# A pipelined RWKV mixer: the order of the instruction lists of one step rearranged on every engine

### What does this kernel compute?

```python
mod = (silu(c) @ wmod).reshape(32, 6, 1, 256)          # sa, ca, ga, sb, cb, gb
h = layernorm(x) * (1 + ca) + sa
# mixer, rows of 512 tokens, 4 heads of 64
b_a = x_last - x                                       # token shift
x5 = x[None] + b_a[None] * miu                         # five blends: w, k, v, r, g
w = td_miu + tanh(w_in @ tdA) @ tdB
k = k_in @ Wk.T * exp(minimum(w, 0))
v, r, g = v_in @ Wv.T, r_in @ Wr.T, tanh(g_in @ Wg1) @ Wg2
for t:                                                 # per head
    kv = outer(v_t, k_t)
    y_t = (S + u * kv) @ r_t
    S = S * exp(w_t) + kv
x = x + ga * ((groupnorm(y) * gamma + beta) * g) @ Wo.T
h = layernorm(x) * (1 + cb) + sb
# feed-forward, the part inside the mixer phase
xn = h / sqrt(mean(h * h) + eps) * norm_weight
logits = xn @ router_weight.T + router_bias
probs = softmax(logits)
# then each expert takes its top 1024 tokens, runs its two layers, and scatters back
```

### Which lines change?

No instruction is added to the steady step or taken from it (only semaphore increments that pass a bank over at the pipeline's start and end differ). TensorE runs the sums for the group norm (SS) and level 2 right behind the first two `miu`; the transposes of the finished table rows (XT) stand between tdA and tdB, and the logits (LG) behind K's product. VectorE runs, at the step's end, double 64, then the norm's offset, then the states S, then double 1 and its merge, then the start of the mean square; the table rows move into the next step, behind the blend of K. The softmax's first part stands behind K's product, its last behind level 16. ScalarE and GpSimd follow in the same order.

```diff
...
-tl = Banks(ctx, nc, 6, 2, ["XT0", "XT1", "SS", "LG", "RB0", "RB1", "WO0", "WO1"], "tl")
+tl = Banks(ctx, nc, 6, 2, ["SS", "XT0", "XT1", "LG", "RB0", "RB1", "WO0", "WO1"], "tl")
...
         miu(cur, S_W)
     if cur:
         miu(cur, S_K)
+    if old:
+        lv.wait_drained(pe, old, "Y1")
+        tl.wait_free(pe, old, "SS")
+        for c in range(CT):
+            for k in range(2):
+                last = nc.tensor.matmul(tl.tile("SS")[32 * k:32 * k + 32, 0:TQ], sel[:, c, :],
+                                        ysq[:, c, k * TQ:(k + 1) * TQ], start=(c == 0), stop=(c == CT - 1))
+        tl.fill(last, "SS")
...
+    if mid:
+        need(pe, upd_done, mid, 1)
+        diagonal(mid, "lv2_")
+    if cur:
+        need(pe, x5_done, cur, 2)
+        project_narrow(cur, "tdA", tdA, S_W, 0)
+        miu(cur, S_V)
     if fin:
         need(pe, tok_done, fin)
         for c in range(CT):
@@ -777,14 +794,26 @@
...
-    if old:
-        lv.wait_drained(pe, old, "Y1")
-        tl.wait_free(pe, old, "SS")
...
+    if cur:
+        pj.wait_drained(pe, cur, "tdA")
+        for g in range(2):
+            pj.wait_free(pe, cur, f"tdB{g}")
...
+        for g in range(2):
+            pj.fill(last[g], f"tdB{g}")
+    if mid:
+        need(pe, upd_done, mid, 2)
+        diagonal(mid, "lv4_")
+    if cur:
...
+            project(cur, f"K{c}", Wk, S_K, c * P, (c + 1) * P)
     if fin:
         tl.wait_drained(pe, after(fin), "XT1")
...
-    if mid:
-        need(pe, upd_done, mid, 1)
-        diagonal(mid, "lv2_")
-    if cur:
-        need(pe, x5_done, cur, 2)
...
-    if cur:
-        pj.wait_drained(pe, cur, "tdA")
...
-    if mid:
-        need(pe, upd_done, mid, 2)
-        diagonal(mid, "lv4_")
-    if cur:
...
@@ -1062,6 +1064,42 @@
     if cur:
         blend(cur, S_K)
     if fin:
+        need(dve, rr_done, fin)
+        need_dma(dve, tbl_out, fin, back=2)
+        for q in range(NC):
+            last = nc.vector.scalar_tensor_tensor(out=tbl[:, fin.odd, q, 0:C], in0=h2[:, q, :],
+                                                  scalar=rr[:, q:q + 1], in1=nw[:, :],
+                                                  op0=ALU.mult, op1=ALU.mult)
+        last.then_inc(tok_done.sem, 1)
+    if mid:
+        lv.wait_filled(dve, mid, "lv2_1")
+        double(mid, 2)
+        merge(mid, "lv2_", 2)
+    if cur:
...
+    if mid:
+        lv.wait_filled(dve, mid, "lv4_1")
+        double(mid, 4)
+        merge(mid, "lv4_", 3)
+    if old:
+        tl.wait_drained(dve, old, "SS")
+
...
+    if cur:
+        lv.wait_filled(dve, cur, "KT1", back=2)
+        for g in range(2):
...
+    if fin:
         late = after(fin)
         tl.wait_filled(dve, late, "LG")
...
-    if mid:
-        lv.wait_filled(dve, mid, "lv2_1")
-        double(mid, 2)
...
-    if old:
-        tl.wait_drained(dve, old, "SS")
...
-    if cur:
-        lv.wait_filled(dve, cur, "KT1", back=2)
...
     if cur:
         blend(cur, S_R)
     if mid:
         lv.wait_filled(dve, mid, "lv8_1")
         double(mid, 8)
         merge(mid, "lv8_", 4)
+    if old:
+        for c in range(CT):
+            tl.wait_filled(dve, old, f"RB{c}")
+            tl.drain(nc.vector.tensor_tensor(gn[:, c, :], ys[:, c, :], tl.tile(f"RB{c}")[:, :], ALU.mult),
+                     f"RB{c}")
...
+    if mid:
+        lv.wait_filled(dve, mid, "lv16_1")
+        double(mid, 16)
+        merge(mid, "lv16_", 5)
     if fin:
         need(dve, exp_done, fin)
         nc.vector.tensor_reduce(lsum[:, :], lex[:, :, :], AX.X, ALU.add).then_inc(soft.sem, 1)
...
-    if old:
-        for c in range(CT):
-            tl.wait_filled(dve, old, f"RB{c}")
...
-    if mid:
-        lv.wait_filled(dve, mid, "lv16_1")
-        double(mid, 16)
...
-    if old:
-        need(dve, rstd_done, old)
-        nc.vector.scalar_tensor_tensor(out=off[:, :], in0=mv[:, :, 0], scalar=-1.0, in1=rstd[:, :],
-                                       op0=ALU.mult, op1=ALU.mult).then_inc(off_done.sem, 1)
     if mid:
...
         double(mid, 64)
     if old:
+        need(dve, rstd_done, old)
+        nc.vector.scalar_tensor_tensor(out=off[:, :], in0=mv[:, :, 0], scalar=-1.0, in1=rstd[:, :],
+                                       op0=ALU.mult, op1=ALU.mult).then_inc(off_done.sem, 1)
+    if old:
         need(dve, xh_done, old)
...
-    if old:
-        need(dve, ms_done, old)
-        nc.vector.tensor_scalar(msr[:, :], ms[:, :], 1.0 / C, RMS_EPS, ALU.mult, ALU.add)\
-          .then_inc(msr_done.sem, 1)
-    if cur:
-        pj.wait_filled(dve, cur, "lv1_1")
-        double(cur, 1)
     if mid:
         lv.wait_filled(dve, mid, "KV")
...
     if cur:
+        pj.wait_filled(dve, cur, "lv1_1")
+        double(cur, 1)
+    if cur:
         need(dve, acc_zero, cur)
         merge(cur, "lv1_", 1)
     if old:
-        need(dve, rr_done, old)
-        need_dma(dve, tbl_out, old, back=2)
...
-        last.then_inc(tok_done.sem, 1)
+        need(dve, ms_done, old)
+        nc.vector.tensor_scalar(msr[:, :], ms[:, :], 1.0 / C, RMS_EPS, ALU.mult, ALU.add)\
+          .then_inc(msr_done.sem, 1)
...
+    if cur:
+        add(cur, S_V)
+        add(cur, S_R)
     if fin:
         tl.wait_drained(pool, after(fin), "LG")
...
-    if cur:
-        add(cur, S_V)
-        add(cur, S_R)
...
+    if old:
+        tl.wait_filled(act, old, "SS")
+        need(act, rs_done, old, back=1)
+        tl.drain(nc.scalar.activation(std[:, :], tl.tile("SS")[0:HD, 0:TQ], ACT.Sqrt, bias=eps4[:, :]), "SS")
...
+    if cur:
+        pj.wait_filled(act, cur, "tdA")
+        pj.drain(nc.scalar.activation(tw[:, :], pj.tile("tdA")[:, 0:T // 2], ACT.Tanh), "tdA")
     if fin:
         late = after(fin)
...
-    if old:
-        tl.wait_filled(act, old, "SS")
...
-    if cur:
-        pj.wait_filled(act, cur, "tdA")
...
-    if fin:
-        need(act, soft, fin, 2)
-        nc.scalar.activation(lex[:, :, :], lsh[:, :, :], ACT.Exp).then_inc(exp_done.sem, 1)
     if cur:
...
+    if fin:
+        need(act, soft, fin, 2)
+        nc.scalar.activation(lex[:, :, :], lsh[:, :, :], ACT.Exp).then_inc(exp_done.sem, 1)
+    if cur:
...
+    if nxt:
+        need(act, H_in, nxt)
+        nc.scalar.activation(hs[2 * LR:P, :, :].bitcast(F32R), hs[0:2 * LR, :, :], ACT.Copy)\
+          .then_inc(twice_done.sem, 1)
     if old:
...
-    if nxt:
-        need(act, H_in, nxt)
-        nc.scalar.activation(hs[2 * LR:P, :, :].bitcast(F32R), hs[0:2 * LR, :, :], ACT.Copy)\
...
```

More of the change, by code:

```diff
@@ L768, in step @@
                     miu(cur, S_K)
+                if old:
[6 more added lines that the diff above has]
+                    tl.fill(last, "SS")
+                elif fin:
+                    tl.pass_over(pe, None, after(fin), "SS")
+                if mid:
[5 more added lines that the diff above has]
+                    miu(cur, S_V)
                 if fin:
@@ L779, in step @@
                         tl.pass_over(pe, None, old, job)
-                if old:
-                    lv.wait_drained(pe, old, "Y1")
-                    tl.wait_free(pe, old, "SS")
-                    for c in range(CT):
[L784 to L787, removed]
-                if fin:
[L789 to L797, removed]
-                if mid:
-                    need(pe, upd_done, mid, 1)
-                    diagonal(mid, "lv2_")
-                if cur:
-                    need(pe, x5_done, cur, 2)
-                    project_narrow(cur, "tdA", tdA, S_W, 0)
-                    miu(cur, S_V)
                 if cur:
@@ L824, in step @@
                         project(cur, f"K{c}", Wk, S_K, c * P, (c + 1) * P)
+                if fin:
+                    tl.wait_drained(pe, after(fin), "XT1")
+                    tl.wait_free(pe, after(fin), "LG")
+                    for q in range(NC):
+                        for c in range(CT):
+                            last = nc.tensor.matmul(tl.tile("LG")[:, q * E:(q + 1) * E], xnT[:, c, q * P:(q + 1) * P],
+                                                    Rw[:, c, :], start=(c == 0), stop=(c == CT - 1))
+                    tl.fill(last, "LG")
+                elif old:
+                    tl.pass_over(pe, None, old, "LG")
                 if mid:
@@ L1104, in step @@
                                  f"K{c}")
+                if fin:
+                    late = after(fin)
+                    tl.wait_filled(dve, late, "LG")
+                    need(dve, kept, fin, back=1)
+                    tl.drain(nc.vector.tensor_tensor(lgt[:, :, :], tl.tile("LG")[:, 0:NC * E].rearrange("p (q e) -> p q e", e=E),
+                                                     rb[:, :].unsqueeze(1).to_broadcast([P, NC, E]), ALU.add), "LG")
+                    tl.wait_drained(dve, late, "LG")
+                    nc.vector.tensor_reduce(lmx[:, :], lgt[:, :, :], AX.X, ALU.max).then_inc(soft.sem, 1)
+                    need(dve, soft, fin, 1)
+                    nc.vector.tensor_tensor(lsh[:, :, :], lgt[:, :, :], lmx[:, :].unsqueeze(2).to_broadcast([P, NC, E]),
```

(34 more changed lines are left out.)

### What does the profiler show before the change?

The page is one execution under the profiler, slowest core; times in us unless marked ns, Lnnn a source line. Parts: engine busy times, 40 slices in busy tenths (PEclk is TensorE's granted clock), DMA queues, the critical chain, the costliest instruction groups (busy, mean ns, idle before and its releaser), DMA issues. The chain is left out here.

```text
span 3375.7 us, 89028 instructions
## 1 busy us (share of the span) xinstructions
PE 2591.1 (77%) x36484; PEld 1908.1 (57%) x36484; DVE 2204.5 (65%) x4343; ACT 1148.7 (34%) x2117; POOL 1353.8 (40%) x1105
## 2 busy tenths in 40 slices
PE   5563687888788888888888887862119999999998
PEld 2221355555555555555555555552118898888987
DVE  5553456666666666666666666655947778787785
ACT  4552243534434344443544435331002112121121
POOL 3564333433333333343333333311004655656555
PEclk8887789989888988888989889875559999999999
DMA  4777312222122221212212122114072544535343
GB/s 152 222 213 210 82 41 79 62 65 76 54 73 62 77 64 54 80 54 79 62 55 85 51 77 62 62 58 67 0 78 65 116 103 105 113 85 121 96 102 51
DMA packets 221795, 288.18 MB, mean 85 GB/s; under 512 B 50481, under 2 KB 170241, under 8 KB 219297
## 3 DMA queue, kind: packets, MB, share of 16 engines
q1 hardware_dynamic: 192800, 231.74, 24.8%
q0 software_dynamic: 28672, 51.46, 7.9%
HBM read 165.51 MB, written 107.15 MB: 81 GB/s over the span
## 5 line engine op out<-in xcount | busy, mean ns | idle before, releaser
L1223 POOL TENSOR_TENSOR x<-tt,hpm 128x512 f32<-128x512 f32 x320 | 384.5, 1228 | 817.2 <-DVE tt L1015 817.2
L1871 ACT ACTIVATE logits<-xb,b 128x512 f32<-128x512 f32 x256 | 168.2, 687 | 637.3 <-PE xb L1728 506.4
L1053 DVE TENSOR_TENSOR KG<-KG,full 128x512 f32<-128x512 f32 x192 | 151.3, 788 | 224.5 <-PE lv L758 124.9
L1745 PE MATMUL xb<-w_high,h_high 128*128 128x256 f32 x1024 | 292.2, 285 | 0.0
L1745 PE MATMUL xb<-w_high,h_low 128*128 128x256 f32 x1024 | 289.7, 283 | 0.0
L1745 PE MATMUL xb<-w_low,h_high 128*128 128x256 f32 x1024 | 289.7, 283 | 0.0
L131 POOL TENSOR_TENSOR w_low<-w,w_high 128x2048 fp32r<-128x2048 f32 x32 | 155.6, 4864 | 271.0 <-DVE w_high L127 260.4
L1015 DVE SCALAR_TENSOR_TENSOR tt<-pj,col,bam 128x512 f32<-128x512 f32 x320 | 222.1, 743 | 46.2 <-PE pj L721 45.5
L758 PE MATMUL lv<-RF,KG 64*32 64x32 f32 x16384 | 179.8, 207 | 93.5 <-issue 55.5
L758 PEld LDWEIGHTS lv<-RF,KG 64*32 64x32 f32 x16384 | 160.6, 110 | 148.5 <-issue 146.8
L1906 POOL DMA_INDIRECT out_dram<-out_rows,token x128 | 217.2, 1697 | 63.2 <-issue 37.2
(11 more groups left out here) (243 smaller groups left out, 5974.8 us busy)
## 6 DMA issues: line engine op xcount, KB each, us to landing
hs<-scratch_loT SPq DMA_DIRECT2D x32, 640.0 KB, 6.1
scratch_table<-tbl SPq DMA_DIRECT2D x32, 544.0 KB, 4.3
x<-in_x_dram SPq DMA_DIRECT2D x32, 512.0 KB, 5.2
scratch_hT<-hp SPq DMA_DIRECT2D x32, 512.0 KB, 5.8
hpm<-scratch_hT SPq DMA_DIRECT2D x32, 512.0 KB, 3.8
xm_in<-in_x_dram SPq DMA_DIRECT2D x32, 512.0 KB, 3.9
mb<-scratch_mod SPq DMA_DIRECT2D x32, 512.0 KB, 4.9
scratch_table<-mb SPq DMA_DIRECT2D x32, 512.0 KB
```

The source lines that it names most:

```text
L1053: nc.vector.tensor_tensor(K4[:, :, 0, :], K4[:, :, 0, :], f2[:, :, 1:2].to_broadcast([P, n, L]), ALU.mult)
L1223: nc.gpsimd.tensor_tensor(x5[:, slot, c, :], tt[:, (2 * s + c) % T_RING, :], hp[:, row.odd, c, 1:T + 1], ALU.add).then_inc(x5_done.sem, 1)
L1745: last = nc.tensor.matmul(xb.tile(f"Y{j}")[:, (k % 2) * C:(k % 2 + 1) * C], h[:, f, k * P:(k + 1) * P].bitcast(F32R), w[:, f, :].bitcast(F ...
L1871: xb.drain(nc.scalar.activation(h_raw[:, f // 2 % 2, f % 2, :], xb.tile(f"H{g}{f}")[:, 0:TB], ACT.Gelu, bias=b1[:, mid.odd, f:f + 1]), f"H ...
```

### How long did it take before?

| | us |
|---|---|
| median of 3 runs | 3369.28 (3353.55 to 3378.5) |
| profiled execution, its time | 3377.46 |
| its span | 3375.7 |
| TensorE busy in the span | 2591.1 (77%) |
| VectorE busy in the span | 2204.5 (65%) |
| TensorE busy, 1000 to 1400 us (steady mixer) | 331.52 of 400, granted clock 0.88 |
| VectorE busy, same stretch | 261.75 |
| ScalarE and GpSimd busy, same stretch | 178.05 and 146.69 |

### What happened to the run time?

New time over old: 0.9848, so faster.

The changed kernel took 3315.62 us (median of 4 runs, 3303.79 to 3323.34) beside 3363.72 us for the kernel before in the same comparison: a ratio of 0.9848, 95% interval 0.9808 to 0.9889. A second comparison on another chip gave 3330.01 against 3363.48 us, ratio 0.9898 (0.9839 to 0.9957). The profiled execution has a span of 3313.9 us, against 3375.7 us before.

A forecast was written before the change was run, and what follows sets the result against it. TensorE's in-order list was the nearest bound, about 50 us of work and 10 us of holes per step. Removing 2.7 + 1.0 + 0.3 + 0.7 = 4.7 us over some 33 steps gives 155 us: 3369 to 3214 us, range 3160 to 3290.

The forecast's parts named there:

- holes shorter by 4.7 us: TensorE's holes per mixer step: waits of 2.7, 1.0, 0.3 and 0.7 us removed, no work removed from any engine.
- the table rows were said to have slack: On VectorE, the later norm offset and table rows have slack, so their move was given no cost.
- the old 1.0 us: TensorE's wait before tdB for a blend, 1.0 us per step, to be filled by the transposes.
- The states' wait: TensorE's state product waits 2.9 us per step for VectorE's states; putting the states first removes 2.7 us.
- The transposes of the table rows: On TensorE, they fill the time in which tdB waited for a blend, 1.0 us per step.
- The small terms: TensorE's waits before level 16 and before K or R, counted at 0.3 and 0.7 us per step.
- Level 16's wait: TensorE's 1.0 us before level 16, mostly covered by the logits behind K; 0.3 us counted because miu R comes later.
- the one ahead of R's second product: TensorE's wait before K or R, 1.05 us per step, of which 0.7 us was counted as removed.
- The wait for the logits on VectorE: VectorE's 3.9 us per step goes, as level 2 no longer stands behind transposes and logits; doublings start earlier.
- R's blend does wait for its miu: On VectorE, miu R comes 2 us later and its blend will wait about 1 us.
- The strongest way to the other side: R's blend delays level 8 onward by 7 us per step against 4.7 removed: 3445 us; slower by over 1%, chance 0.04.

### Why the prediction had the direction but three times the size

A step became 1.8 us shorter, and 1.6 us of that is TensorE's work, which fell from 49.1 to 47.5 us at a higher clock (0.89 to 0.91 in the stretch 600 to 2100 us). Its holes went only from 10.2 to 10.0 us. The forecast was the reverse: work unchanged, holes shorter by 4.7 us. So the direction was right by a gain that the forecast had not counted, and that is luck.

- **Main cause of the shortfall: the table rows were said to have slack, and they had none.** The forecast put their move into the next step, behind K's blend, at nothing. Before, each row took 477 ns. In the new place GpSimd's four adds for the blends of W and K run at the same time, and each row took 1109 ns, 4.2 us per step instead of 1.7. They stand between K's blend and level 2's doubling, and V's blend behind those is what TensorE's tdB product waits for: 1.85 us per step, where the forecast wanted the old 1.0 us gone. With GpSimd's two adds of K held back until level 2 was doubled, and nothing else changed, a row took 649 ns, that wait 0.6 us, and the kernel 3242.84 us against 3330.01 us for the changed kernel on the same chip: 2.2 us per step, 1.5 of them holes and 0.7 work. That is 0.9627 of the kernel before, where the forecast was 3214 of 3369, 0.954: the larger part of the missing gain is this one collision. Even so the forecast's mechanism is not restored: that kernel has 8.2 us of holes per step, 1.9 fewer than the kernel before, and 2.3 us less work. With the rows on ScalarE (and one factor left out) the kernel took 3241.6 us, ratio 0.9682.

- **That GpSimd holds up VectorE here is shown by holding two of its adds back.** With K's adds later, and the rows in the same place with the same operands, the median row fell from 1308 to 474 ns. The Trainium skill's page "SBUF — State Buffer", section "SBUF: two separate sides", says that a VectorE instruction with two SBUF inputs and a GpSimd instruction that reads SBUF lock each other out of a shared pair of ports for a whole instruction. By that rule the rows (h2 and norm_weight, both in SBUF) should suffer and the blends, with one input in PSUM, should not: the trace agrees, 477 to 1109 ns for the rows and 743 ns before and after for the blends, which overlap the same adds.

- **The states' wait went as forecast, 2.9 us per step, but much of it came back elsewhere, and its going is not what made TensorE's work cheaper.** Before, TensorE stood idle for 4.16 us ahead of the state product. The windows of the kernel before, with the clock as third number from the end (1.00 is 2.4 GHz, 0.50 is 1.2 GHz), show a slow stretch of about 12 us behind that hole:

```profile
1204.00:1208.00 4.00, 0.42 (x8) 0.17 (x4) 2.71 (x8) 3.52 (x7) 2.58 (x3) 1.00 0.00 0
1208.00:1212.00 4.00, 2.67 (x24) 2.30 (x24) 3.56 (x10) 0.72 (x2) 0.00 (x0) 0.60 0.02 4
1212.00:1216.00 4.00, 2.96 (x8) 1.98 (x9) 2.13 (x4) 1.52 (x3) 1.30 (x2) 0.50 0.02 4
1216.00:1220.00 4.00, 4.00 (x23) 2.38 (x22) 0.60 (x1) 3.34 (x5) 3.65 (x3) 0.62 0.00 0
1220.00:1224.00 4.00, 3.84 (x147) 2.81 (x146) 2.42 (x7) 1.42 (x3) 0.24 (x1) 1.00 0.04 12
```

  It is tempting to credit the cheaper work to the closed hole, and the runs do not bear it out. The state product (its group, 600 to 2100 us: first the kernel before, then that kernel with only the states moved, then the changed kernel without the states' move) did get cheaper with the hole gone:

```profile
L968 PE MATMUL lv<-RF,S 64*64 64x128 f32 x600 | 51.2, 330 | 73.9 <-DVE S L1189 73.5
L968 PE MATMUL lv<-RF,S 64*64 64x128 f32 x624 | 40.0, 275 | 0.0
L970 PE MATMUL lv<-RF,S 64*64 64x128 f32 x624 | 51.4, 322 | 69.7 <-DVE S L1199 69.4
```

  But TensorE's work as a whole, in the same two runs (only the states moved, then all but the states moved), is lower where the hole stayed:

```profile
600.00:2100.00 1500.00, 1260.82 (x24828) 859.58 (x24826) 1017.63 (x2085) 665.22 (x1284) 559.28 (x542) 0.90 0.23 68
```

```profile
600.00:2100.00 1500.00, 1209.04 (x24244) 838.96 (x24242) 1029.23 (x2051) 657.47 (x1273) 565.40 (x535) 0.91 0.22 67
```

  By step that is 48.7 us of work and 9.2 of holes with only the states moved (57.96 us per step), and 47.4 us of work and 11.4 of holes with all but the states moved (58.86 us per step). The mean granted clock of the runs was 0.872 and 0.881, and 0.874 for the kernel before on the same chip. So the lower work came with the rest of the new order, which by itself also lengthened the holes; moving the states then took 1.4 us of holes off it (11.4 to 10.0), half of the 2.9 us. In the changed kernel the slow stretches lie elsewhere: in one step of the trace they stand behind the stop at the miu and behind the tdB wait (1.86 us), and the K products at 1320 us took 5.00 us instead of 3.70:

```profile
1308.00:1312.00 4.00, 3.52 (x104) 1.68 (x105) 4.00 (x6) 1.30 (x3) 3.61 (x4) 0.66 0.00 0
...
1320.00:1324.00 4.00, 4.00 (x38) 1.94 (x27) 3.61 (x6) 0.54 (x2) 0.27 (x1) 0.64 0.02 4
```

  Which of the moves in the rest of the order lowers the work was not measured.

- **Removing one engine's hole does not remove the next engine's work.** The forecast subtracted TensorE's waits as if VectorE's tail would follow. VectorE still has double 1 and its merge behind the states, then the blends that free TensorE's banks. In the changed kernel the miu waits for that merge 0.8 us per step (21.9 us in 26), a wait that was not there; K's transposes wait 0.5 us for ScalarE and the table's transposes 0.4 us for the rows. With only the states moved, in the kernel before, the time fell by just 0.45% (3332.26 against 3346.05 us): TensorE then stopped at the miu for W's blend and for ScalarE's doubling of `hs`. With everything but the states moved it was 0.2% above the kernel before (3353.18 us).

- **The transposes of the table rows were to fill the time ahead of tdB, a term of 1.0 us, and the wait grew instead.** They were counted at 1.91 us, their price in the slow stretch; at the full clock they take 1.09 us, which fills less. Even with the table rows off VectorE tdB waited 1.5 us per step, so the rows' collision is not all of this wait.

- **The small terms were wrong as well.** Level 16's wait was to shrink by 0.3 us and grew from 1.0 to 1.3 us per step; the one ahead of R's second product was to lose 0.7 us and stayed (26.3 us in 12 waits, 30.0 in 13). The wait for the logits on VectorE did go (97.1 to 8.0 us). R's blend does wait for its miu, 1.0 and 1.5 us in two steps of the trace, as forecast. The strongest way to the other side, that this wait would make the kernel slower, did not occur.

### What carries over to other kernels?

When an instruction moves in a list, price it in its new company: look which other engines run in that stretch, and take a duration from a row of the profile where the same kind of operands met the same neighbours. The kernel before had such rows: a doubling's K and R products behind V's blend took 1.32 and 1.75 us beside two of GpSimd's adds (from 1234.48 us, 2.95 us long), where the K product at 1222.32 us took 0.69. VectorE's timeline in the kernel before:

```profile
1234.98 1.32 DVE L1053 TENSOR_TENSOR KG<-KG,full 128x512 f32<-128x512 f32 x1
1236.23 1.75 DVE L1054 TENSOR_TENSOR RF<-RF,full 128x512 f32<-128x512 f32 x1
```

A hole on the busiest engine is worth its length only if the engine that fed it has nothing left to do behind it; follow that engine's list to the next thing the first one needs. A short wait on an engine with time to spare, here GpSimd's adds (2.6% of the time), can be worth more than a reordering of the two busy ones (1.0 to 1.5%). And test a saving that looks like the clock's by closing the hole alone: here that left the clock where it was.

### What did the runs show of the hardware?

A very small VectorE instruction can take a whole microsecond beside GpSimd. Before, the norm's offset (128x4), which starts behind GpSimd's root and beside its subtractions, took 996 ns; moved behind double 64 it takes about 150 ns, and the tiny product of level 64 (128x8), about 150 ns before, now takes the microsecond in its place. VectorE's timeline in the kernel after:

```profile
1293.02 1.00 DVE L1057 TENSOR_TENSOR full<-full 128x8 f32<-128x8 f32 x1
1293.94 0.15 DVE L1176 SCALAR_TENSOR_TENSOR off<-mv,rstd 128x4 f32<-128x4 f32 x1
```

GpSimd's two subtractions for the next row ran from 1292.74 to 1294.99 us. The cost goes to whichever VectorE instruction of this kind stands there; GpSimd's adds for the blends changed little on average, 1230 to 1278 ns. How much of each collision is waiting and how much is slower running was not measured.
